# Local-attention tower: the queries' l2 norm moved from a multiplication of the rotated queries into the scale of the exponential

### What is the reference?

```python
HEADS, DIM_HEAD, WINDOW, QK_SCALE = 16, 64, 64, 8.0
def l2norm(t):
    return t / jnp.maximum(jnp.linalg.norm(t, axis=-1, keepdims=True), 1e-12)
def local_attention(q, k, v):
    ...
    sim = jnp.einsum('bhwie,bhwje->bhwij', bq, bk2) * QK_SCALE
    sim = jnp.where(mask, -jnp.finfo(sim.dtype).max, sim)
    attn = jax.nn.softmax(sim, -1)
    ...
def attn_layer(x, Wqkv, qs, ksc, Wo):
    ...
    q = l2norm(q) * qs
    k = l2norm(k) * ksc
    ...
    q = q * cos * scale + rotate_half(q) * sin * scale
    k = k * cos * inv + rotate_half(k) * sin * inv
    out = local_attention(q, k, v)
    ...
```

### Which lines change?

The rotated queries are no longer multiplied by their `rn`. The scores then carry the query's norm as a factor of each row. The exponential takes `rn` of the row and head as its `scale` (a value per partition) beside the bias, and the negated maximum, taken on the unscaled scores, is multiplied by `rn` in one more DVE instruction of 128x4 for each quarter (four in a unit). `largest` waits for its own reductions (`mx_found`) and for `rn`. The keys are normalized as before (`normalize_k`). PE's transposes of the queries wait for the sum of cosine and sine part in place of the normalization. POOL's power for the next unit's queries, which overwrites `rn`'s half 0, waits for the last exponentials of the unit in the middle. The mask's value goes from -1e30 to -1e22.

```diff
-    mask = np.repeat(np.where(ok, 0.0, -1e30)[None], TILES, 0)
-    mask[0, :WIN, :WIN] = -1e30
+    mask = np.repeat(np.where(ok, 0.0, -1e22)[None], TILES, 0)
+    mask[0, :WIN, :WIN] = -1e22
...
-                if g % 2 == 0:
-                    pe.wait_ge(s["turned"], nth("turned", k, g // 2))
+                if g == 0:
+                    pe.wait_ge(s["added"], nth("added", k, 0))
+                elif g == 2:
+                    pe.wait_ge(s["turned"], nth("turned", k))
...
-                    tile = sm[:, r, e, i, :]
-                    last = nc.scalar.activation(tile, tile, ACT.Exp, bias=minus_max[:, r, e, i:i + 1])
+                    tile, head = sm[:, r, e, i, :], 2 * (QUADS * r + i) + e
+                    last = nc.scalar.activation(tile, tile, ACT.Exp, bias=minus_max[:, r, e, i:i + 1],
+                                                scale=rn[:, 0, head:head + 1])
...
                     nc.vector.reduce_max(minus_max[:, r, e, :], sm[:, r, e, :, :], AX, negate=True)\
+                        .then_inc(s["mx_found"], 1)
+                dve.wait_ge(s["rn_ready"], nth("rn_ready", k, 0))
+                for e in range(2):
+                    dve.wait_ge(s["mx_found"], nth("mx_found", k, 2 * r + e))
+                    nc.vector.tensor_tensor(minus_max[:, r, e, :], minus_max[:, r, e, :],
+                                            rn[:, 0, 2 * QUADS * r + e:2 * QUADS * (r + 1):2], ALU.mult)\
                         .then_inc(s["mx_ready"], 1)
...
-            def normalize(u, b, half):
-                k = 2 * u + b
-                both = turn_c[:, half, :, :]
-                dve.wait_ge(s["added"], nth("added", k, half))
-                dve.wait_ge(s["rn_ready"], nth("rn_ready", k, half))
-                nc.vector.tensor_tensor(both, both, rn[:, half, :].unsqueeze(2).to_broadcast([P, HEADS, HD]), ALU.mult)\
+            def normalize_k(u, b):
+                k = 2 * u + b
+                keys = turn_c[:, 1, :, :]
+                dve.wait_ge(s["added"], nth("added", k, 1))
+                dve.wait_ge(s["rn_ready"], nth("rn_ready", k, 1))
+                nc.vector.tensor_tensor(keys, keys, rn[:, 1, :].unsqueeze(2).to_broadcast([P, HEADS, HD]), ALU.mult)\
                     .then_inc(s["turned"], 1)
...
-                B(normalize, 0)
-                B(normalize, 1)
+                B(normalize_k)
...
-                pool.wait_ge(s["turned"], nth("turned", k - 1, half))
+                if half == 0:
+                    pool.wait_ge(s["probs_ready"], nth("probs_ready", k - 1, 3))
+                else:
+                    pool.wait_ge(s["turned"], nth("turned", k - 1))
                 nc.gpsimd.tensor_tensor(rn[:, half, :], ss[:, half, :], minus_half[:, :], ALU.pow)\
                     .then_inc(s["rn_ready"], 1)
```

More of the change, by code:

```diff
@@ L901, in local_tower @@
             xT_full=1, xT_kept=1, even_full=3, odd_full=3, even_kept=3, odd_kept=3,
-            squares_summed=2, ss_ready=2, turn_s_ready=2, rn_ready=2, c_turned=2, added=2, turned=2, k_moved=1,
+            squares_summed=2, ss_ready=2, turn_s_ready=2, rn_ready=2, c_turned=2, added=2, turned=1, k_moved=1, mx_found=4,
             turn_T_full=4, turn_T_kept=4, s0_full=2, s1_full=2, s0_drained=2, s1_drained=2, mx_ready=4, probs_ready=4,
```

### Where does the old version spend its time?

The page is one execution under the profiler, slowest core; times in us unless marked ns, Lnnn a source line. Parts: engine busy times, 40 slices in busy tenths (PEclk is TensorE's granted clock), DMA queues, the critical chain, the costliest instruction groups (busy, mean ns, idle before and its releaser), DMA issues. The chain is left out here.

```text
span 5321.2 us, 100707 instructions
## 1 busy us (share of the span) xinstructions
PE 4811.7 (90%) x32560; PEld 3343.7 (63%) x32560; DVE 3388.5 (64%) x6482; ACT 2626.6 (49%) x5782; POOL 1831.7 (34%) x1348
## 2 busy tenths in 40 slices
PE   4699999599999999999999999999999968885999
PEld 2477777466666666666666666666666646664566
DVE  4566666477777777777777777777777756665222
ACT  1233333266666666666666666666666623333222
POOL 1000000154554555544444455445544413332000
PEclk8899999799999999999999999999999989887999
DMA  0000000311112111211121112111211020000000
GB/s 16 0 17 12 12 12 12 126 31 31 31 39 76 31 30 30 82 28 29 31 84 31 31 31 84 31 31 30 60 30 29 26 96 12 12 12 21 5 6 6
DMA packets 139150, 178.60 MB, mean 34 GB/s; under 512 B 27047, under 2 KB 116762, under 8 KB 137180
## 3 DMA queue, kind: packets, MB, share of 16 engines
q1 hardware_dynamic: 138332, 177.47, 11.4%
q0 software_dynamic: 768, 0.53, 0.0%
HBM read 99.01 MB, written 20.99 MB: 23 GB/s over the span
## 5 line engine op out<-in xcount | busy, mean ns | idle before, releaser
L1108 PE MATMUL lt_a<-lt_wqkv,lt_xsT 128*128 (+1 forms) x2304 | 1115.2, 607 | 47.3 <-DVE lt_out_tile L1557 46.0
L1627 POOL TENSOR_TENSOR lt_turn_s<-lt_raw,lt_rot_s 128x512 f32<-128x512 f32 x384 | 525.3, 1389 | 776.3 <-DVE lt_ss L1461 776.3
L1632 POOL TENSOR_TENSOR lt_rn<-lt_ss,lt_minus_half 128x16 f32<-128x16 f32 x192 | 654.9, 3411 | 0.0
L1108 PEld LDWEIGHTS lt_a<-lt_wqkv,lt_xsT 128*128 128x128 f32 x2304 | 393.1, 190 | 372.1 <-issue 361.7
L1108 PE MATMUL lt_o<-lt_w,lt_yT 128*128 128x341 f32 x1536 | 474.3, 451 | 1.2 <-ACT lt_yT L1389 1.2
L1339 ACT ACTIVATE lt_raw<-lt_a 128x512 f32<-128x512 f32 x384 | 228.1, 594 | 490.4 <-PE lt_a L1108 490.4
L1369 ACT ACTIVATE lt_sm<-lt_sm,lt_minus_max 128x128 f32<-128x128 f32 x1536 | 468.5, 391 | 0.6
L621 ACT ACTIVATE ma_probs<-ma_s,ma_bias 128x128 f32<-128x128 f32 (+7 forms) x256 | 189.6, 741 | 413.5 <-DVE ma_bias L568 413.5
L1108 PEld LDWEIGHTS lt_o<-lt_w,lt_yT 128*128 128x128 f32 x1536 | 284.7, 190 | 160.3 <-issue 46.1
L508 PE MATMUL ma_s<-kT_all,ma_qz 128*128 (+3 forms) x768 | 325.8, 536 | 37.7 <-ACT ma_probs L621 28.7
L1647 POOL TENSOR_TENSOR lt_rstd<-lt_ve,lt_minus_half 128x1 f32<-128x1 f32 x96 | 52.6, 548 | 876.8 <-DVE lt_ve L1520 876.8
(11 more groups left out here) (259 smaller groups left out, 10182.8 us busy)
## 6 DMA issues: line engine op xcount, KB each, us to landing
lt_v_back<-lt_v SPq DMA_DIRECT2D x192, 260.0 KB, 3.4
lt_wqkv<-in_ffn_wqkv SPq DMA_DIRECT2D x6, 3072.0 KB, 14.5
lt_xs<-tower_rows SPq DMA_DIRECT2D x192, 64.0 KB, 1.8
lt_x<-tower_rows SPq DMA_DIRECT2D x96, 128.0 KB, 2.0
tower_rows<-lt_out_tile SPq DMA_DIRECT2D x96, 128.0 KB, 1.7
ma_qz<-qT_all SPq DMA_DIRECT2D x64, 128.0 KB, 2.2
lt_w<-in_ffn_w SPq DMA_DIRECT2D x6, 1364.0 KB
lt_trig<-in_trig SPq DMA_DIRECT2D x48, 128.0 KB, 2.1
```

Source lines behind the costliest of these rows:

```text
L1108: return nc.tensor.matmul(out, lhsT, rhs, start=start, stop=stop)
L1627: last = nc.gpsimd.tensor_tensor(turn_s[:, half, :, first:first + H2], raw[b][:, half, :, other:other + H2], rot_s[:, half, first:first + ...
L1632: nc.gpsimd.tensor_tensor(rn[:, half, :], ss[:, half, :], minus_half[:, :], ALU.pow)\
```

### How long did it take before?

| | before |
|---|---|
| median of 3 runs | 5325.87 us (5323.97 to 5328.95) |
| the profiled execution | 5322.98 us, span 5321.2 us |
| PE (matmul) busy | 4811.7 us, 90% |
| DVE busy | 3388.5 us, 64% |
| ACT busy | 2626.6 us, 49% |
| POOL busy | 1831.7 us, 34% |
| from 1200 to 4200 us (tower): PE / DVE / ACT / POOL busy | 2889.94 / 2137.63 / 1836.45 / 1484.87 of 3000 us |
| granted TensorE clock from 1200 to 4200 us | 1.00 |

### Faster or slower?

Slower: a run takes 0.7% more time than it did.

The kernel takes 5363.03 us after the change (median of 4 runs; 5358.87 to 5369.5), against 5326.15 us before (median of 4 runs, the 3 above and one more): slower by 0.7%, ratio 1.007 with a 95% interval of 1.0057 to 1.0083. The profiled execution has a span of 5357.1 us against 5321.2 us. The granted clock is 1.00 from 1200 to 4200 us in both.

A forecast was written before the change was run, and what follows sets the result against it. The prediction took PE to bound the tower, busy 2890 of 3000 us. Removed multiplication 0, added ones 0 to 0.05 us a unit, longer exponentials 0 to 20 us: sum 0 to +25, likeliest +5, 5331 us, range 5317 to 5350.

The forecast's parts named there:

- the price of one exponential: ACT's exponentials with bias and scale per partition: 0 to 0.06 us more each, 0 to 20 us in all.
- no change as the likeliest case: Whole kernel: same time given chance 0.55, against slower 0.36 and faster 0.09.
- six to eight exponentials: Before PE's transposes of the probabilities, in slots with the table load: taken as 7 in each of 48 slots.
- the other slots hide it: Slots between those with a table load before the exponentials: slack hides the longer exponentials.
- the removed multiplication is worth nothing: DVE before PE's output projection: about 117 us of DVE time removed where DVE idles, worth 0 on the path.
- the added multiplications cost next to nothing on the path: DVE's four multiplications of the maxima, between masks and feed-forward evictions: some 0.7 us a unit, 0 to 0.05 on the path.
- The way to a faster kernel: POOL's held power moves its sine products off DVE's gated product; a third of PE's 64.6 us goes, 5304 us; faster 0.09.

### Why was the prediction wrong?

**The main cause.** The kernel is 37 us (0.7%) slower because the exponential takes its scale from a second per-partition operand. An exponential of 128x128 took 0.305 us of busy time with the bias alone as such an operand and 0.398 us with bias and scale. With this operand alone added to the kernel before (a column of ones), it took 5366.56 us against 5325.36 us. With the change as it is but for an immediate number as the scale, it took 5322.49 us.

**The step that failed** is the price of one exponential, and with it the sum. The prediction named this mechanism and the right place: in every other slot ScalarE loads a table just before the exponentials, and PE's transposes wait there. It put 0 to 0.06 us on each of seven exponentials in 48 slots, 0 to 20 us, in a sum of 0 to 25 us whose likeliest value it took as 5 us: a time of 5331 us, with no change as the likeliest case. Measured are 0.093 us and eight exponentials: 48 x 8 x 0.093 = 35.7 us. The price was taken from the kernel's one activation with two per-partition operands, whose mean is 453 ns against the exponential's 391 ns. That activation is an Identity that reads PSUM and the exponential reads SBUF; the exponential with two operands has a mean of 482 ns. The row compared was not like for like, and I used the difference as an upper bound. The prediction then also took a low value within the bound as the likeliest. The two busy times that it set aside, 0.403 and 0.305 us, differ by 0.098 us; that this is near the price is luck, because a busy time leaves out what an instruction overlaps with the one before it: in a pair (two of 0.453 us took 0.81 us) that is one of two, in a run of exponentials (twelve of 0.391 us took 3.62 us) eleven of twelve.

Other rows of the kernel before held the price. These activations have no per-partition operand (busy us, mean ns, idle before; the first and the last read PSUM, the second SBUF):

```profile
L1382 ACT ACTIVATE lt_oT<-lt_p 128x512 f32<-128x512 f32 x192 | 104.2, 595 | 193.7 <-PE lt_p L1211 193.6
...
L1395 ACT ACTIVATE lt_gate<-lt_gate 128x341 f32<-128x341 f32 x192 | 83.3, 481 | 5.6 <-DVE lt_gate L1535 4.5
...
L1331 ACT ACTIVATE lt_xsT<-lt_s 128x256 f32<-128x256 f32 x96 | 36.8, 383 | 118.6 <-PE lt_s L1115 118.6
```

From 256 to 512 columns the mean grows from 383 to 595 ns, 0.83 ns a column. By that, as an estimate, 128 columns take 277 ns from PSUM and 304 ns from SBUF. The Identity's 453 ns are then 176 ns more for two operands, 88 ns each, and the exponential's 391 ns are 87 ns more for one. At 0.088 us for eight exponentials the sum would have been 34 us. The estimate also puts the two kinds of row 27 ns apart without any operand; whether the memory or the function makes that difference, no run separates.

The Trainium skill, page "ScalarE: Activation LUTs", section "What ACT_TABLE_LOAD costs", says that each per-partition pointer operand of an activation adds about 93 ns. The trace agrees: 0.398 - 0.305 = 0.093 us by busy time, 482 - 391 = 91 ns by the mean.

**Eight, not seven.** The prediction said that six to eight exponentials stand on PE's path and took seven. In the kernel PE's first four transposes wait for the sixth exponential and the next four for the eighth. PE's weight loads (PEld) for the transposes show both waits; before, with the exponentials of the same slot in the first line, and after (start us, us, engine, line, operation, idle before it):

```profile
2548.02 3.62 ACT L1369 ACTIVATE lt_sm<-lt_sm,lt_minus_max 128x128 f32<-128x128 f32 x12
...
2549.94 0.42 PEld L1182 LDWEIGHTS lt_p<-lt_ident,lt_sm 128*128 128x128 f32 x4 [0.66 <-ACT lt_sm L1369]
2550.52 0.42 PEld L1182 LDWEIGHTS lt_p<-lt_ident,lt_sm 128*128 128x128 f32 x4 [0.17 <-ACT lt_sm L1369]
```

```profile
2568.14 0.42 PEld L1184 LDWEIGHTS lt_p<-lt_ident,lt_sm 128*128 128x128 f32 x4 [1.22 <-ACT lt_sm L1371]
2568.91 0.42 PEld L1184 LDWEIGHTS lt_p<-lt_ident,lt_sm 128*128 128x128 f32 x4 [0.35 <-ACT lt_sm L1371]
```

After, twelve exponentials begin at 2565.67 us and take 4.72 us, each 0.482 us long, so that one starts every (4.72 - 0.482) / 11 = 0.385 us, and the eighth ends at 2565.67 + 7 x 0.385 + 0.482 = 2568.85 us; the second four start at 2568.91 us. From the first exponential to the second four it is 2.50 us before and 3.24 us after. That is 0.74 us more, which is eight times 0.093 us, and the slots with the load grew by about as much, from 34.01 to 34.73 us.

**That the other slots hide it was right.** The prediction put nothing on the slots without the table load. They last 33.77 us before and 33.78 us after. When the scale operand was added to the exponentials of these slots alone, ScalarE was busy 71 us longer and the kernel took 5327.48 us, no measurable change. When the table was loaded earlier, in ScalarE's idle time at the start of the slot, the kernel with the long exponentials took 5303.4 us, less than before the change. The load had then been costing the kernel before as well, by estimate 34.01 - 33.52 = 0.49 us in each of its slots; the kernel before with an early load was not run.

**That the removed multiplication is worth nothing was right.** The prediction held that VectorE would only idle longer until PE's output projection. VectorE's normalizations went from 192 with 235.9 us to 96 with 120.9 us, and its idle time before the residual addition went from 329.3 to 444.1 us, by the same 115 us. VectorE's waits, first of the kernel before and then of the kernel after (total us, times, longest us):

```profile
DVE lt_x L1505 <- PE lt_o L1108: 329.3, 95, 4.5
...
DVE lt_gate L1535 <- PE lt_o L1108: 50.4, 96, 4.1
```

```profile
DVE lt_x L1514 <- PE lt_o L1108: 444.1, 96, 4.9
...
DVE lt_gate L1544 <- PE lt_o L1108: 8.3, 9, 4.1
```

**That the added multiplications cost next to nothing on the path was right too.** The prediction put 0 to 0.05 us a unit on them. They have a mean of 157 ns, 53.4 us in all, and shorten VectorE's wait for PE at the feed-forward gate from 50.4 to 8.3 us: 42 us of them lie in idle time there. The 5322.49 us with an immediate number as the scale hold the removed and the added multiplications together and are no measurable change from 5325.36 us.

**The way to a faster kernel did not come.** The prediction's rival was that GpSimd's power, held until the last exponentials, would move GpSimd's multiplications with the sines away from VectorE's gated product, and that a third of PE's wait for that product would go. GpSimd's power now does wait for the last exponentials, 130.8 us in all, but its wait for VectorE's sums of squares, ahead of the multiplications with the sines, shrinks from 776.3 to 680.1 us, and PE's wait for the gated product stays at 65.3 us against 64.6 us.

### What carries over to other kernels?

Folding a multiplication of a whole tile into the operands of a later activation is not free: here it cost 0.093 us for every activation that got the new per-partition operand, the sixteen small activations of a unit paid it sixteen times, and it moved work from an engine that had idle time to one that stands before PE. Price such an operand from rows that differ in nothing else, or take the other differences out first, as with the rows at other widths here; and then look in the timeline at the one place where the engine is late, here the slot whose table load stands between the last copy and the first exponential. Where a loop holds several copies of a stage, compare the copies: the same code was hidden in one slot and on the path in the next.

### What did the runs show of the hardware?

The table for the exponentials is loaded in different places in alternate slots: 49 times directly before the exponentials and 46 times before the copies of the output transposes, where ScalarE is idle. A load takes 1283 ns in either place, as the groups of the kernel after show:

```profile
L1371 ACT ACT_TABLE_LOAD x49 | 62.9, 1283 | 0.9
...
L1385 ACT ACT_TABLE_LOAD x46 | 59.0, 1283 | 2.0
```

One exponential of a single column (203 ns) at the start of the slot put all 96 loads into the idle place and made the kernel 1.1% faster than the kernel after the change (5303.4 against 5363.03 us). Whether it does as much for the kernel before was not tried.
